# A fused macaron layer on one core: the segment order on four engines, the pipeline stages and the PSUM banks are chosen anew

**Profile.** The page is one execution under the profiler, slowest core; times in us unless marked ns, Lnnn a source line. Parts: engine busy times, 40 slices in busy tenths (PEclk is TensorE's granted clock), DMA queues, the critical chain, the costliest instruction groups (busy, mean ns, idle before and its releaser), DMA issues.

```text
span 1983.0 us, 92641 instructions
## 1 busy us (share of the span) xinstructions
PE 1539.8 (78%) x40960; PEld 1248.4 (63%) x40960; DVE 1431.6 (72%) x3975; ACT 1112.9 (56%) x2017; POOL 585.7 (30%) x453
## 2 busy tenths in 40 slices
PE   5777977777887777877777877777877787887756
PEld 4666766666766565766566766566766566766644
DVE  4678777678676778766788776788776788776653
ACT  7655555555555555555555555555555555565526
POOL 1332233222233222333232333222333222333300
PEclk9788999899998989998999998989988989998876
DMA  3000000000000000000000000000000000000000
GB/s 119 2 3 3 14 9 8 14 13 14 14 8 8 14 13 14 14 3 14 14 14 14 14 4 13 14 14 13 14 3 14 14 13 9 9 3 9 8 8 17
DMA packets 21838, 26.45 MB, mean 13 GB/s; under 512 B 2240, under 2 KB 20800, under 8 KB 21440
## 3 DMA queue, kind: packets, MB, share of 16 engines
q1 hardware_dynamic: 21440, 20.54, 3.2%
HBM read 12.14 MB, written 8.39 MB: 10 GB/s over the span
## 4 chain that ended last, share of the span: by engine, by line
DVE 43%; PE 41%; issue 12%; ACT 3%; DVEq 1%; POOL 0%; ACTq 0%; POOLq 0%
PE ps L250 13%; PE ps L232 9%; DVE prod L1057 5%; DVE TZ L1062 4%; PE ps L383 4%; DVE CV L1040 4%; PE ps L241 4%; DVE T L1098 3%; PE ps L225 3%; DVE XK L1027 2%; PE ps L218 2%; DVE XR L1027 2%; DVE st L1006 2%; DVE OB L1086 2%; PE ps L393 2%
## 5 line engine op out<-in xcount | busy, mean ns | idle before, releaser
L1040 DVE SCALAR_TENSOR_TENSOR CV<-ps,cw,CV 128x256 f32<-128x256 f32 x576 | 231.8, 470 | 58.0 <-ACT CV L630 57.4
L250 PE MATMUL ps<-GK,T 32*32 32x32 f32 x8192 | 109.5, 208 | 194.7 <-DVE T L1098 193.5
L250 PEld LDWEIGHTS ps<-GK,T 32*32 32x32 f32 x8192 | 94.5, 119 | 254.7 <-DVE T L1098 207.8
L383 PEld LDWEIGHTS ps<-MV,Z 32*32 32x32 f32 x16384 | 169.9, 108 | 117.7 <-DVE MV L1078 83.8
L383 PE MATMUL ps<-MV,Z 32*32 32x16 f32 x16384 | 194.9, 182 | 50.0 <-DVE MV L1078 21.5
L1166 DVE TENSOR_TENSOR Z<-GZ,ps 128x512 f32<-128x512 f32 x32 | 22.0, 687 | 288.0 <-PE ps L250 288.0
L953 POOL TENSOR_TENSOR ST<-GB,msk 128x512 f32<-128x512 f32 x32 | 41.5, 1297 | 550.1 <-ACT GB L839 550.1
L250 PE MATMUL ps<-WP,KD 32*32 32x64 f32 x8192 | 138.8, 216 | 55.3 <-issue 55.1
L232 PE MATMUL ps<-w_r_ffn,XR 128*128 128x256 f32 x512 | 176.9, 506 | 0.3 <-issue 0.3
L250 PEld LDWEIGHTS ps<-WP,KD 32*32 32x32 f32 x8192 | 122.7, 105 | 69.9 <-issue 63.1
L907 POOL TENSOR_TENSOR XK<-XK 128x512 f32<-128x512 f32 x32 | 38.5, 1203 | 421.2 <-ACT XK L671 421.2
(11 more groups left out here) (139 smaller groups left out, 3638.6 us busy)
## 6 DMA issues: line engine op xcount, KB each, us to landing
X<-in_x SPq DMA_DIRECT2D x32, 256.0 KB, 3.1
out_x<-X SPq DMA_DIRECT2D x32, 256.0 KB, 2.1
KQI<-in_blocks SPq DMA_DIRECT2D x2, 256.0 KB, 4.2
KD<-in_blocks SPq DMA_DIRECT2D x2, 256.0 KB, 4.8
w_r_ffn<-in_wT_r_ffn SPq DMA_DIRECT2D x1, 256.0 KB, 3.0
w_k_ffn<-in_wT_k_ffn SPq DMA_DIRECT2D x1, 256.0 KB, 3.6
w_v_ffn<-in_wT_v_ffn SPq DMA_DIRECT2D x1, 256.0 KB, 4.6
w_k<-in_wT_k SPq DMA_DIRECT2D x1, 256.0 KB, 4.4
```

The source lines that it names most:

```text
L250: last = mm(ps[rows, o:o + n], stat[rows, pk].rearrange("p s c -> p (s c)"), mov[rows], **flags)
L383: last = mm(ps[rows, o:o + C], Z2[g % 2][rows, pk, ab * U:(ab + 1) * U], MV[g % 2][rows, pk, ab, :], start=True, stop=True)
L1040: stt(d4[:, m], src, cw[:, i, m, tap:tap + 1], d4[:, m], ALU.mult, ALU.add).then_inc(signal, 1)
```

**Timings so far.**

| what | value |
|---|---|
| median of 3 runs | 1991.36 us (1989.83 to 1998.37) |
| profiled execution, its time / its span | 1984.79 us / 1983.0 us |
| TensorE matmul busy | 1539.8 us, 78% of the span |
| VectorE busy | 1431.6 us, 72% |
| ScalarE busy | 1112.9 us, 56% |
| GpSimd busy | 585.7 us, 30% |
| chain that ended last, by engine | VectorE 43%, TensorE 41%, issue 12%, ScalarE 3% |
| mean granted TensorE clock | 0.902 |

**Computes.**

```python
x = x + 0.5 * ffn(layernorm(x))                 # r, k, v projections with token shift
x = x + attn(layernorm(x))
x = x + 0.5 * ffn(layernorm(x))

# attn: q, k, v = silu(depthwise_conv4(h @ W)); q and k are L2-normed
def step(S, inp):                               # a scan over the 4096 tokens
    qt, kt, vt, gt, bt = inp
    S = S * jnp.exp(gt)[..., None, None]
    pred = jnp.einsum('bhk,bhkv->bhv', kt, S)
    dv = (vt - pred) * bt[..., None]
    S = S + jnp.einsum('bhk,bhv->bhkv', kt, dv)
    ot = jnp.einsum('bhk,bhkv->bhv', qt, S)
    return (S, ot)
# then o is RMS-normed, gated with silu(h @ Wg) and multiplied by Wo
```

**Modification.** The segments themselves, their shapes and their tiles are the same. Their order in the loops of TensorE, ScalarE, GpSimd and VectorE is new, and so are the passes by which each group trails; the loops make 38 passes instead of 37 (GpSimd 38 instead of 36). The table of PSUM banks is new, and with it the waits that protect a shared bank. ScalarE changes its table of functions four times a pass instead of six. The diff is cut to the bank table, two of the changed waits, and the parts of the orders around the solve, its products and the table changes.

```diff
-PS = {"xt1": 5, "yt": 1, "xt3": 5, "r1": 1, "k1": 4, "v1": 2, "r3": 2, "k3": 5, "v3": 3, "wo": 3, "g": 4, "dd": 5,
...
+PS = {"xt1": 3, "yt": 0, "xt3": 0, "r1": 4, "k1": 6, "v1": 6, "r3": 0, "k3": 6, "v3": 5, "wo": 4, "g": 5,
+      "dd": 4, "eq": 1, "ssk": 3, "oss": 0, "gr0": 3, "d0": 1, "gr1": 1, "d1": 1, "gr2": 6, "d2": 1,
+      "gr3": 5, "d3": 0, "t0": 1, "t1": 6, "kc0": 3, "kc1": 4, "qc0": 5, "qc1": 2, "vc0": 2, "vc1": 4,
+      "ch": 7}
...
             def d_product1(g):
                 pe.wait_ge(s["wp"], 2 * g + 1)
-                if g:
-                    pe.wait_ge(s["ro"], g)
-                if g < 1:
-                    pe.wait_ge(s["gs"], g + 2)
+                pe.wait_ge(s["mt"], 4 * g + 1)
...
             def d_product2(g):
                 pe.wait_ge(s["wp"], 2 * g + 2)
-                pe.wait_ge(s["mt"], 4 * g + 1)
+                pe.wait_ge(s["mt"], 4 * g + 2)
...
-            for step in range(GROUPS + 5):
...
-                on(t_product, step - 3, 1)
-                on(t_product, step - 3, 2)
-                on(t_product, step - 3, 3)
-                on(turn2, step - 1)
-                on(t_product, step - 3, 4)
-                on(decay_sums, step - 2)
-                on(o_squares, step - 4)
-                on(t_product, step - 3, 5)
-                on(t_product, step - 3, 6)
-                on(t_product, step - 3, 7)
-                on(decay_steps, step - 2)
-                on(d_product0, step - 3)
-                on(d_product1, step - 3)
-                on(d_product2, step - 3)
-                on(d_product3, step - 3)
-                on(k_proj, step - 1)
-                on(chain, step - 3, 0)
-                on(turn1, step)
...
-                on(t_product, step - 2, 0)
+            for step in range(GROUPS + 6):
+                on(chain, step - 5, 0)
+                on(turn3, step - 6)
+                on(ffn1_r, step - 2)
+                on(chain, step - 5, 1)
+                on(ffn1_v, step - 2)
+                on(chain, step - 5, 2)
+                on(gate, step - 3)
+                on(chain, step - 5, 3)
+                on(turn1, step - 1)
+                on(ffn3_r, step - 6)
+                on(chain, step - 5, 4)
+                on(v_proj, step - 3)
+                on(chain, step - 5, 5)
+                on(ffn3_k, step - 6)
+                on(chain, step - 5, 6)
+                on(k_squares, step - 3)
+                on(decay_sums, step - 3)
+                on(chain, step - 5, 7)
+                on(turn2, step - 2)
+                on(ffn1_k, step - 1)
+                on(t_product, step - 4, 0)
+                on(t_product, step - 4, 1)
+                on(t_product, step - 4, 2)
+                on(ffn3_v, step - 6)
+                on(t_product, step - 4, 3)
+                on(t_product, step - 4, 4)
+                on(k_proj, step - 2)
+                on(o_squares, step - 5)
+                on(t_product, step - 4, 5)
+                on(d_product0, step - 4)
+                on(t_product, step - 4, 6)
+                on(q_proj, step - 2)
+                on(t_product, step - 4, 7)
+                on(d_product1, step - 4)
+                on(wo, step - 5)
+                on(d_product2, step - 4)
+                on(gram0, step - 3)
+                on(decay_steps, step - 3)
+                on(d_product3, step - 4)
+                on(gram1, step - 3)
+                on(gram2, step - 3)
+                on(gram3, step - 3)
...
-                silu_set()
...
-                ln_exp_set()
...
                 silu_set()
+                on(silu_v, step - 4)
+                on(o_square, step - 6)
+                on(t_out0, step - 5)
...
                 ln_exp_set()
...
+                on(t_out1, step - 5)
...
                 silu_set()
...
                 ln_exp_set()
...
-            for step in range(GROUPS + 5):
...
-                on(solve_sub, step - 3, 14)
-                on(t_turn, step - 3)
-                on(k_normed, step - 2)
-                if step == 3:
-                    no_state()
-                on(d_out0, step - 3)
-                on(shift1, step)
-                on(d_out1, step - 3)
-                on(g_reduce, step - 2)
-                on(d_out2, step - 3)
-                on(d_out3, step - 3)
-                on(o_norm, step - 4)
-                on(conv_k, step - 1)
...
+            for step in range(GROUPS + 6):
+                on(g_reduce, step - 4)
+                on(d_out1, step - 5)
+                on(gates_in, step - 3)
+                on(x2, step - 6)
+                on(conv_q, step - 3)
+                on(d_out2, step - 5)
+                on(stats3, step - 6)
+                on(d_out3, step - 5)
+                on(shift3, step - 6)
+                on(gram0, step - 4)
+                on(gram1, step - 4)
+                on(gram2, step - 4)
+                on(shift1, step - 1)
+                on(gram3, step - 4)
+                if step == 5:
+                    no_state()
+                on(chain, step - 5, 0)
+                on(a_turn, step - 4)
+                on(solve_mul, step - 4, 0)
+                on(chain, step - 5, 1)
+                on(solve_sub, step - 4, 0)
+                on(o_turn, step - 5, 0)
+                on(solve_mul, step - 4, 1)
+                on(solve_sub, step - 4, 1)
+                on(mix_k3, step - 6)
...
+                on(solve_sub, step - 4, 14)
+                on(t_turn, step - 4)
+                on(o_turn, step - 5, 3)
+                on(conv_v, step - 3)
+                on(o_merge, step - 5)
                 on(stats1, step)
+                on(k_normed, step - 3)
+                on(mix_r1, step - 1)
+                on(chain, step - 5, 7)
+                on(x3, step - 6)
+                on(d_out0, step - 4)
+                on(conv_k, step - 2)
+                on(o_norm, step - 5)
+                on(v_turn, step - 3)
```

More of the change, by code:

```diff
@@ L254, in ffn3_v @@
                 pe.wait_ge(s["ka3"], g + 1)
-                if GROUPS - 3 <= g < GROUPS - 1:
-                    pe.wait_ge(s["x2"], g + 2)
+                if g == GROUPS - 3:
+                    pe.wait_ge(s["gram_used"], 4 * g + 12)
                 if g < GROUPS - 3:
-                    pe.wait_ge(s["gram_used"], 4 * g + 13)
-                if g >= GROUPS - 1:
+                    pe.wait_ge(s["gs"], g + 4)
+                if g >= GROUPS - 2:
                     pe.wait_ge(s["x3"], g)
@@ L268, in t_product @@
                     if g < GROUPS - 1:
-                        pe.wait_ge(s["cq"], 6 * g + 12)
-                        pe.wait_ge(s["tapq"], g + 2)
+                        pe.wait_ge(s["eq"], g + 2)
+                    if g == GROUPS - 1:
+                        pe.wait_ge(s["gram_used"], 4 * g + 2)
                 if q == 4:
-                    if g < GROUPS - 1:
-                        pe.wait_ge(s["rnk"], g + 2)
+                    if g < GROUPS - 3:
+                        pe.wait_ge(s["relu1"], g + 4)
+                    if g >= GROUPS - 3:
+                        pe.wait_ge(s["relu3"], g - 1)
                 bk = PS["t0"] if q < 4 else PS["t1"]
@@ L278, in d_product0 @@
             def d_product0(g):
+                pe.wait_ge(s["wp"], 2 * g + 1)
                 pe.wait_ge(s["wp"], 2 * g + 1)
@@ L297, in wo @@
                 pe.wait_ge(s["ot"], g + 1)
-                if g >= 2:
-                    pe.wait_ge(s["x3"], g - 1)
+                if g < GROUPS - 3:
+                    pe.wait_ge(s["ck"], 6 * g + 24)
+                    pe.wait_ge(s["tapk"], g + 4)
+                if g == GROUPS - 3:
+                    pe.wait_ge(s["cv"], 6 * g + 18)
+                    pe.wait_ge(s["tapv"], g + 3)
+                if g == GROUPS - 2:
+                    pe.wait_ge(s["e"], g + 2)
+                if g == GROUPS - 1:
+                    pe.wait_ge(s["x2"], g)
                 rows_out(PS["wo"], w["o"], OT, s["wo_ps"])
@@ L303, in turn2 @@
                 pe.wait_ge(s["xn2"], g + 1)
-                pe.wait_ge(s["th1"], g + 1)
+                if g == 3:
+                    pe.wait_ge(s["mt"], 4 * g - 8)
+                if g >= 4:
+                    pe.wait_ge(s["th3"], g - 3)
+                if 1 <= g < 3:
+                    pe.wait_ge(s["yt"], g)
                 turn(PS["yt"], XN[1], s["yt_ps"])
@@ L316, in d_product3 @@
                 pe.wait_ge(s["wp"], 2 * g + 2)
[L317 to L320, removed]
+                if g:
+                    pe.wait_ge(s["ro"], g)
+                if g == 0:
+                    pe.wait_ge(s["yt"], g + 3)
                 for i in range(RING):
@@ L329, in k_proj @@
                 pe.wait_ge(s["yt"], g + 1)
[L330 to L333, removed]
+                if g:
+                    pe.wait_ge(s["cv"], 6 * g)
                     pe.wait_ge(s["rnk"], g)
-                if g >= 2:
-                    pe.wait_ge(s["mt"], 4 * g - 6)
+                    pe.wait_ge(s["tapv"], g)
```

(228 more changed lines are left out.)

129 lines of the change are left out of this document (removed).

**Effect.** The median of 4 runs is 1778.18 us (1770.41 to 1790.15) against 1994.86 us for the kernel before on the same chip.

The account below looks back on a forecast made before the run. The prediction took TensorE and VectorE waiting for each other around the solve to set the group's 57.6 us. From 1991 us it took 155 us for shorter groups and added 40 us for filling and draining: 1876 us, between 1800 and 1965.

Parts of the forecast that it names:

- the two engines wait for each other around the solve: In each group, VectorE waits 9.1 us at its first d_out for TensorE's products, TensorE 6.1 us for t_turn; sets 57.6 us.
- 5 of the 9.1 us go; the rest comes back: VectorE's wait at the first d_out shrinks by 5 us, other waits return; a group takes about 52.6 us.
- the sum: Old time less the gain over 31 intervals plus longer filling and draining: 1991 - 155 + 40 = 1876 us.
- The filling and draining: Time before and behind the chain's copies, 146 us; one more pass and a later chain add an estimated 40 us.
- the steady part: The repeated groups between filling and draining: about 52.6 instead of 57.6 us each, 155 us less over 31 intervals.
- ScalarE's fewer table changes lie off the path: On ScalarE, making fewer table changes was given no share in the forecast gain.

**Why the prediction was wrong.**

The forecast was 1876 us, between 1800 and 1965, and the kernel took 1778.2 us: the direction was right and so was the place, but the time lay below the range. The main cause of the measured gain is that VectorE no longer idles between t_turn (the end of the solve) and d_out0, the first of its four additions that take up TensorE's d_products: that wait was 9.0 us a group and is gone. With d_out0 alone moved back up by five segments, to behind o_merge, a wait of 4.7 us a group returned and the kernel took 1914.8 us instead of 1778.2 us; with half of that move the wait was 2.1 us and the time 1834.2 us. About 3 us of the wait went because TensorE answers sooner, by its own new order: in one group, at about 1030 us, its first d_product ends 7.9 us behind t_turn, where d_out0 could start only 11.0 us behind it before. That part is read from the traces and was not tested by itself.

- That the two engines wait for each other around the solve and that this sets the group's time: borne out. VectorE's idle time fell from 14.2 to 4.2 us a group, TensorE's wait for t_turn from 6.1 to 0.4 us, and the group from 57.6 to 50.6 us.
- **The step that failed: "5 of the 9.1 us go; the rest comes back" as waits of d_product1 to 3 for the d_outs in their shared bank, and for ScalarE's t_outs (its copies of the t_products out of PSUM) and taps.** All of the 9 us went, and those other waits did not come. After the change, from 500 to 1500 us, TensorE has no row of a d_product that waits for a d_out or a t_out. VectorE's waits at the other three d_outs went from 2.2 to 1.0 us a group, and its waits for the taps, with which ScalarE starts each convolution, from 1.5 us to none. The order puts enough work between two d_outs that the shared bank costs little. New waits are those at x2, where VectorE adds the attention's output, 0.8 us, and 0.7 us more at the chain's copies. VectorE's waits from 500 to 1500 us, before (L1186, L1203 and L1214 are the other d_outs, L1040 the convolutions; us in total, times, longest; 17.3 groups; other rows left out):

```profile
DVE CV L1040 <- ACT CV L630: 26.8, 17, 2.4
DVE Z L1214 <- issue: 14.0, 8, 2.0
DVE Z L1203 <- issue: 11.4, 8, 2.2
...
DVE Z L1186 <- issue: 6.6, 10, 1.1
...
DVE Z L1214 <- PE ps L250: 4.3, 9, 1.8
DVE Z L1186 <- DVE Z L1166: 2.4, 7, 0.8
```

  And after (L1127 the chain's copy, L1235 a d_out, L1269 x2; 19.8 groups):

```profile
DVE MV L1127 <- PE ps L408: 24.1, 14, 1.9
DVE Z L1235 <- issue: 19.2, 12, 2.2
DVE X L1269 <- PE ps L233: 15.8, 18, 1.9
```

- A term that the sum lacked: VectorE's instructions were taken to last as long as before. They last 3.0 us a group longer, 46.4 instead of 43.4 us. The largest part is VectorE's four masked copies into KD: they took 1.7 us a group before and 3.8 us after, because two now run beside GpSimd instructions. With these two GpSimd instructions cut to a sixteenth, the two copies fell from 1.61 and 1.33 us to 0.81 and 0.44 us, and the kernel took 1672.3 us. One instruction of two elements per partition beside another GpSimd instruction adds 1.1 us (0.15 to 1.21 us on average). So some of the gain was given back here, and the net gain of 7.1 us a group is 10.1 us less idle time minus 3.0 us of longer work. The forecast had 5 us less idle time and no longer work: its two errors are opposite in sign, and the first is the larger.
- The filling and draining were put 40 us longer, and they are 15.5 - 5.0 = 10.5 us longer. One more pass is not one more group's time: ahead of the first copy of the chain VectorE is busy for only 77.4 us in all, over five passes and part of the sixth, where a full pass has 46.4 us of its work. Of the 100 us by which the forecast overshot, 70 come from the steady part (225.1 us less instead of 155) and 30 from here.
- That ScalarE's fewer table changes lie off the path: borne out for the steady part. With six changes a pass again, the group takes 50.5 us, as with four (50.6 us), and only the filling and draining grew, by 9.4 and 2.1 us; the kernel took 1788.3 us.

By measured terms the sum, of the profiled spans, is 1983.0 - 225.1 + 10.5 = 1768.4 us, the span after.

**What to carry to other kernels.**

In a software pipeline over in-order engines, look for the instruction that one engine reaches long before its operand exists, and count how much independent work stands between the request (here t_turn) and its use (d_out0); the wait goes when that work is as long as the other engine's answer, be it that work is added or that the answer is made shorter, and comes back by what is taken away beyond the slack. Once the waits are gone, durations themselves are the next limit, so see whether an order that packs the engines tighter also puts VectorE instructions with two SBUF inputs beside GpSimd's. An added pipeline pass should be priced from the time ahead of the first and behind the last unit of the recurrence, and not at a full pass.

**What the runs showed of the hardware.**

The same VectorE copy of 128 x 256 took 0.43 us alone and 1.61 us when a GpSimd instruction of 1.89 us had begun 0.6 us before it, and an instruction of 2 elements per partition, 0.15 us otherwise, took 1.23 us beside another. VectorE's busy time in a profile holds such hold-ups (the same 3975 instructions were busy for 1431.6 us in one order and 1530.0 us in the other), so it isn't the work alone.

A change of ScalarE's table showed as a load of 1.283 us and little around it: after the change one stands between a ScalarE instruction that ends at 1033.04 us and the next one, which starts at 1034.35 us, 1.31 us in all. The Trainium skill gives about 2.66 us for every switch in "ScalarE: Activation LUTs", section "What ACT_TABLE_LOAD costs", a drain of about 1.38 us included; the load agrees and the drain isn't seen between these two, so the measured 1.31 us decides here.

TensorE's mean granted clock in the window from 500 to 1500 us was 0.89 with d_out0 moved up, 0.91 with half the move, 0.93 after the change and 0.97 with GpSimd's work cut, in the order of TensorE's busy share (85, 87, 89 and 92%). The kernel before, at 80% busy and 0.92, doesn't fit that order, so the share alone doesn't tell the clock.
